# Four graph layers in one kernel: transposes moved from TensorE to DMA, and q and k packed through device memory

## The diff under test

- The transposed x: x is split into high and low first (`x_split`, ScalarE and GpSimd, now for layer 2 too), and each part is transposed by one DMA from SBUF to SBUF (`turn_x`, 128 x 1024 fp16). The transposes on TensorE and both evictions go.
- The exponentials: ScalarE makes the high part and GpSimd the low part in SBUF, and a DMA transposes both (`turn_e`, four per batch). The factor of 1024 moves into the exponential's bias.
- The destination terms: one set of 24 matmuls of two columns gives source and destination terms, and four TensorE transposes spread the destination column over a row. Before there were 24 matmuls of one column and six of 512 columns.
- q and k: one DMA per half stores the four parts to device memory, and six load them into the packed layout; before, twelve DMAs per half went from SBUF to SBUF.
- Nearly all slots of `WHEN` are new (not shown).

```diff
-                for g in range(4):
-                    for r in range(3):
-                        sp.dma_start(qkp[DH * r:DH * r + DH, :, 4 * c + g, :],
-                                     qk16[DH * g:DH * g + DH, c, blocks[r], :]).then_inc(packed[4 * c + g], 16)
+                sp.dma_start(qk_home[c].rearrange("k p n -> p k n"), qk16[:, c]).then_inc(qk_left[c], 16)
+                sp.wait_ge(qk_left[c], count(16, b + 1))
+                home = qk_home[c].rearrange("k (g d) n -> d k g n", d=DH)
+                for r in range(3):
+                    for w, k in enumerate(range(4)[blocks[r]]):
+                        sp.dma_start(qkp[DH * r:DH * r + DH, w, 4 * c:4 * c + 4, :],
+                                     home[:, k]).then_inc(packed[c], 16)
+
+            def turn_x(b, L, w):
+                sp.wait_ge((x_hi, x_lo)[w][L], count(1, b + 1))
+                sp.wait_ge(xT_used[L], count(2, b))
+                sp.dma_start_transpose(t_[L][:, w].rearrange("p t c n -> p (t c) n"),
+                                       x_split[L][:, w].rearrange("p t d -> p (t d)")).then_inc(x_turned[L], 16)
+
+            def turn_e(b, t):
+                sp.wait_ge(e_hi, count(NT, b, t + 1))
+                sp.wait_ge(e_lo, count(NT, b, t + 1))
+                sp.wait_ge(yo_done, count(2, b))
+                sp.dma_start_transpose(eT[:, :, :, P * t:P * t + P].rearrange("p w k q -> p (w k) q"),
+                                       e_split[:, t % 2].rearrange("p w n -> p (w n)")).then_inc(e_turned[t % 2], 16)
...
             def split_x(b, L):
                 pool.wait_ge(x_hi[L], count(1, b + 1))
-                pool.wait_ge(ax_done[L], count(NC, b))
-                pool.tensor_tensor(l_[L][:], res[L][:], h_[L][:], ALU.subtract).then_inc(x_lo[L], 1)
+                split_free(pool, b, L)
+                pool.tensor_tensor(x_split[L][:, 1], res[L][:], x_split[L][:, 0], ALU.subtract).then_inc(x_lo[L], 1)
+
+            def e_low(b, t):
+                pool.wait_ge(e_hi, count(NT, b, t + 1))
+                pool.wait_ge(e_turned[t % 2], count(32, b, 16 * (t // 2)))
+                pool.tensor_tensor(e_split[:, t % 2, 1, :], e[:, t % 2, :], e_split[:, t % 2, 0, :],
+                                   ALU.subtract).then_inc(e_lo, 1)
...
-            def xT_high(b, L, c):
-                act.activation(t_[L][:, 0, c, :], side_bank(f"t{L}", c)[:], ACT.Copy).then_inc(xT_hi[L], 1)
-            def eT_high(b, t):
-                act.activation(eT[:, 0, :, P * t:P * t + P],
-                               side_bank("ta", t)[:].rearrange("p (k q) -> p k q", k=NT),
-                               ACT.Copy, scale=ES).then_inc(eT_hi, 1)
+            def e_high(b, t):
+                act.wait_ge(e_ready, count(NT, b, t + 1))
+                act.wait_ge(e_turned[t % 2], count(32, b, 16 * (t // 2)))
+                act.activation(e_split[:, t % 2, 0, :], e[:, t % 2, :], ACT.Copy).then_inc(e_hi, 1)
...
-            def xT_low(b, L, c):
-                dve.tensor_tensor(t_[L][:, 1, c, :], side_bank(f"t{L}", c)[:], t_[L][:, 0, c, :],
-                                  ALU.subtract).then_inc(xT_lo[L], 1)
-            def eT_low(b, t):
-                dve.scalar_tensor_tensor(eT[:, 1, :, P * t:P * t + P],
-                                         side_bank("ta", t)[:].rearrange("p (k q) -> p k q", k=NT), ES,
-                                         eT[:, 0, :, P * t:P * t + P], ALU.mult, ALU.subtract).then_inc(eT_lo, 1)
+            def columns(b):
+                dve.tensor_scalar(scol[:], side_bank("s", 0)[:, 0:2 * NT].rearrange("p (t a) -> p t a", t=NT),
+                                  1.0 / (XS * WS), None, ALU.mult).then_inc(scol_ready, 1)
...
-            def transpose_x(b, L, c):
-                for t in range(NT):
-                    mm = pe.transpose(bank[:, P * t:P * t + P], res[L][:, t, P * c:P * c + P], ident[:])
-            def transpose_e(b, t):
-                for k in range(NT):
-                    mm = pe.transpose(bank[:, P * k:P * k + P], e[:, t % 2, P * k:P * k + P], ident[:])
-            def gat_dst(b):
-                pairs = [q for k in range(NC) for q in split_pairs(wab_h[:, 1, k, :], wab_l[:, 1, k, :],
-                                                                   t_[2][:, 0, k, :], t_[2][:, 1, k, :])]
-                product(bank[:], pairs).then_inc(db_done, 1)
+            def gat_cols(b):
                 for t in range(NT):
-                    pairs = [q for k in range(NC) for q in split_pairs(t_[2][:, 0, k, o], t_[2][:, 1, k, o],
-                                                                       wab_h[:, 0, k, 0:1], wab_l[:, 0, k, 0:1])]
-                    mm = product(bank[:, t:t + 1], pairs)
+                    pairs = [q for k in range(NC) for q in split_pairs(t_[2][:, 0, t, k, :], t_[2][:, 1, t, k, :],
+                                                                       wab_h[:, :, k], wab_l[:, :, k])]
+                    mm = product(bank[:, 2 * t:2 * t + 2], pairs)
                 mm.then_inc(s_col_done, 1)
+            def gat_spread(b):
+                for t in range(NT):
+                    mm = pe.transpose(bank[:, P * t:P * t + P], scol[:, t, 1:2].broadcast_to([P, P]), ident[:])
+                mm.then_inc(db_done, 1)
```

More of the change, by code:

```diff
@@ L17 @@
 WS = 1024.0
-ES = 1024.0
+LOG_ES = 6.931471805599453
 AXS = 4.0
@@ L27 @@
 UNIT = range(0, SLOTS, 16)
-SETUP_SLOTS = [16, 64, 128, 176, 224, 272, 320, 368, 416]
+SETUP_SLOTS = [16, 64, 128, 176, 224, 272, 368, 416]
 WHEN = {
[L30 to L36, removed]
[4 rows of a table removed]
[L41 to L53, removed]
[4 rows of a table removed]
-}
@@ L59 @@
-SIDE_STAGES = ["q", "k", "v", "r", "y0", "t1", "ax1", "mi1", "mj1", "t2", "db", "s", "wh", "ta", "yo", "t3", "ax3",
-               "mi3", "mj3"]
+    "sync": {"load_xt": [11], "pack": [436, 552], "load_xr": [763], "store": [2264], "turn_x1": [1198, 1344],
+             "turn_x2": [1513, 1568], "turn_e": [1583, 1653, 1674, 1701], "turn_x3": [1944, 1971]},
+    "gpsimd": {"scale_xt": [33], "split_xt": [107], "split_qk": [310, 421, 511, 541], "shift_xr": [1072], "split_x1":
+               [1332], "add_bias1": [1419], "split_x2": [1548], "split_x3": [1950], "add_bias3": [2039], "e_low":
+               [1761, 1767, 1784, 1796], "rsqrt": [1277, 1464, 1930, 2202]},
@@ new lines @@
+    "scalar": {"exp_scores": [519, 535, 551, 568, 583, 600, 616, 631, 647, 663, 679, 696, 711, 727, 743, 759, 775,
+               791, 807, 824, 840, 855, 871, 887, 903, 919, 936, 951, 967, 983, 999, 1015], "evict_pt": [573, 590,
+               605, 621, 637, 653, 669, 685, 701, 717, 733, 749, 765, 781, 797, 813, 829, 845, 861, 877, 893, 909,
+               925, 941, 957, 974, 989, 1005, 1021, 1037, 1053, 1069], "xt_high": [91], "qk_high": [258, 327, 352,
+               517], "v_evict": [599, 604], "r_evict": [973, 1104], "o_high": [1079, 1114], "x_high1": [1252],
+               "ax_high1": [1291, 1335], "x_high2": [1447], "exp_gat": [1639, 1644, 1686, 1706], "e_high": [1643,
+               1652, 1700, 1719], "wh_high": [1638, 1653], "x_high3": [1849], "ax_high3": [1912, 1958]},
@@ new lines @@
+    "vector": {"row_max": [512, 528, 544, 560, 576, 592, 609, 624, 640, 656, 672, 688, 704, 720, 736, 752, 768, 784,
+               800, 817, 833, 848, 865, 880, 896, 912, 928, 944, 960, 976, 992, 1008], "evict_qk": [163, 246, 317,
+               436], "sum_inverse": [949, 1059], "normalise": [1015, 1127], "o_low": [1108, 1135], "add_y0": [1163,
+               1186], "mean_var0": [1210], "apply0": [1237, 1259], "ax_low1": [1358, 1370], "add_mi1": [1376, 1383],
+               "add_mj1": [1400, 1402], "mean_var1": [1403], "apply1": [1436, 1439], "neighbour_max": [1586, 1599,
+               1603, 1614], "columns": [1547], "logit_max": [1625], "logits": [1645, 1649, 1671, 1704], "wh_low":
+               [1661, 1693], "add_yo": [1785, 1829], "mean_var2": [1839], "apply2": [1874, 1879], "ax_low3": [1970,
+               1977], "add_mi3": [1986, 2025], "add_mj3": [1991, 2051], "mean_var3": [2092], "apply3": [2259, 2321]},
@@ new lines @@
+    "tensor": {"scores": [512, 528, 544, 560, 576, 592, 608, 624, 640, 656, 672, 688, 704, 720, 736, 752, 770, 784,
+               800, 816, 833, 848, 865, 880, 896, 912, 928, 944, 960, 977, 992, 1008], "transpose_p": [594, 610, 626,
+               642, 658, 674, 690, 706, 722, 738, 754, 771, 786, 802, 818, 834, 850, 867, 882, 898, 914, 930, 946,
+               962, 978, 994, 1010, 1026, 1042, 1058, 1074, 1090], "times_v": [750, 769, 959, 987, 1031, 1103, 1121,
[3 rows of a table added]
+}
+SIDE_STAGES = ["q", "k", "v", "r", "y0", "ax1", "mi1", "mj1", "db", "s", "wh", "yo", "ax3", "mi3", "mj3"]
@@ L108, in build @@
         wa = sb("wa", [P, 2, NC], F32)
-        wab_h = sb("wab_h", [P, 2, NC, P], F16)
-        wab_l = sb("wab_l", [P, 2, NC, P], F16)
+        wab_h = sb("wab_h", [P, 2, NC], F16)
+        wab_l = sb("wab_l", [P, 2, NC], F16)
```

(123 more changed lines are left out.)

54 lines of the change are left out of this document (14 added, 40 removed), and 11 rows, old and new, of the table WHEN.

## What the kernel has to compute

```python
x = layernorm(x + mha(x, adj, Wq, bq, Wk, bk, Wv, bv, Wo, bo))   # 8 heads of 32, masked softmax
x = layernorm(x + neighbours(x, adj, W1, b1))
x = layernorm(x + gat(x, adj, W2, a_src, a_dst))
x = layernorm(x + neighbours(x, adj, W3, b3))

def neighbours(x, adj, W, b):
    mi, mj = x @ W[:, :D].T, x @ W[:, D:].T
    return deg[None, :, None] * (mi + b) + adj @ mj

def gat(x, adj, W, a_src, a_dst):
    Wh = x @ W
    l = (Wh @ a_src)[:, :, None] + (Wh @ a_dst)[:, None, :]
    l = where(adj == 0, -inf, leaky_relu(l, 0.2))
    return nan_to_num(softmax(l)) @ Wh
```

## Baseline

| | |
|---|---|
| median of three runs | 1257.8 us (1256.99 to 1258.31) |
| the profiled execution's own time | 1260.22 us |
| its span in the profile | 1258.4 us |
| busy: TensorE | 1196.4 us, 95% |
| busy: VectorE | 1108.7 us, 88% |
| busy: ScalarE | 944.5 us, 75% |
| busy: GpSimd | 404.9 us, 32% |
| chain that ended last | 89% TensorE |

### One profiled run, no edit

One profiled execution on the slowest core, in us unless ns is written; L12 is line 12 of the kernel. 1 busy time (PEld: TensorE's weight loads), 2 busy tenths in 40 slices (PEclk: granted clock), 3 DMA queues, 4 the chain that ended last, 5 costly groups with the idle time before them and its releaser, 6 DMA issues.

```text
span 1258.4 us, 30476 instructions
## 1 busy us (share of the span) xinstructions
PE 1196.4 (95%) x10208; PEld 864.9 (69%) x10208; DVE 1108.7 (88%) x2914; ACT 944.5 (75%) x2132; POOL 404.9 (32%) x327
## 2 busy tenths in 40 slices
PE   4899999999999999999999999999999999998875
PEld 1566777777777777777777777777777777776553
DVE  4968989989898999989899998989999898998764
ACT  4898978788787878778787878879787886976221
POOL 2123242342324234232423423242442324231312
PEclk8899999999999999999999999999999999999878
DMA  7122102121110212111121211112121111110001
GB/s 229 43 69 60 27 25 62 35 60 43 43 44 24 62 35 62 41 43 44 29 57 35 62 41 43 44 30 56 35 65 39 43 44 33 37 35 2 17 1 34
DMA packets 56760, 57.68 MB, mean 46 GB/s; under 512 B 7328, under 2 KB 51488, under 8 KB 56608
## 3 DMA queue, kind: packets, MB, share of 16 engines
q1 hardware_dynamic: 56608, 55.74, 16.4%
HBM read 22.15 MB, written 8.39 MB: 24 GB/s over the span
## 4 chain that ended last, share of the span: by engine, by line
PE 89%; DVE 4%; issue 2%; ACT 2%; POOL 0%; POOLq 0%; DVEq 0%; ACTq 0%
PE side_ps L944 46%; PE pt_ps L920 18%; PE o_ps L935 10%; PE s_ps L913 8%; PE side_ps L1004 4%; PE side_ps L1062 2%; DVE res L713 1%; PE side_ps L988 1%; ACT p L455 1%; DVE z L658 1%; ACT pT L464 0%; DVE res L806 0%; POOL x_l L405 0%; DVE o L681 0%; DVE ax L723 0%
## 5 line engine op out<-in xcount | busy, mean ns | idle before, releaser
L658 DVE CUSTOM_DVE_ANT_0 z<-s_ps,mask 128x512 f32<-128x512 f32 x512 | 342.0, 680 | 40.8 <-PE s_ps L913 20.3
L455 ACT ACTIVATE p<-z,nmax 128x512 f32<-128x512 f32 x512 | 371.9, 726 | 2.8 <-DVE nmax L658 2.8
L464 ACT ACTIVATE pT<-pt_ps 128x512 f32<-128x512 f32 x512 | 306.5, 599 | 58.9 <-PE pt_ps L920 54.8
L920 PE MATMUL pt_ps<-ident,p 128*128 128x128 f32 x2048 | 315.3, 277 | 2.6 <-ACT pT L464 2.4
L920 PEld LDWEIGHTS pt_ps<-ident,p 128*128 128x128 f32 x2048 | 243.0, 142 | 52.1 <-issue 24.2
L913 PE MATMUL s_ps<-qkp 96*128 96x512 f16 x512 | 197.0, 386 | 10.3 <-DVE nmax L658 7.0
L935 PE MATMUL o_ps<-pT,v 128*32 128x256 f32 x2048 | 133.6, 384 | 0.0
L392 POOL TENSOR_TENSOR qk<-qk 128x512 f16<-128x512 f32 x64 | 74.4, 1162 | 167.0 <-ACT qk L477 167.0
L713 DVE TENSOR_SCALAR res<-res,mv,rstd 128x256 f32<-128x256 f32 x256 | 117.7, 516 | 6.4 <-POOL rstd L417 6.3
L374 POOL TENSOR_TENSOR xt_l<-xt,xt_h 128x1024 f16<-128x1024 f32 x16 | 37.4, 2340 | 252.5 <-ACT xt_h L470 252.5
L405 POOL TENSOR_TENSOR x_l<-res,x_h 128x1024 f16<-128x1024 f32 x32 | 68.4, 2138 | 139.0 <-ACT x_h L501 139.0
(11 more groups left out here) (123 smaller groups left out, 2527.8 us busy)
## 6 DMA issues: line engine op xcount, KB each, us to landing
qkp<-qk SPq DMA_DIRECT2D x384, 64.0 KB, 2.0
xt<-xT SPq DMA_DIRECT2D x16, 512.0 KB, 3.9
xr<-x SPq DMA_DIRECT2D x16, 512.0 KB, 4.0
out<-res SPq DMA_DIRECT2D x16, 512.0 KB, 2.9
zm<-adj SPq DMA_DIRECT2D x1, 1024.0 KB, 8.6
eT<-adjT SPq DMA_DIRECT2D x1, 1024.0 KB, 10.7
pT<-wq SPq DMA_DIRECT2D x1, 256.0 KB, 2.7
pT<-wk SPq DMA_DIRECT2D x1, 256.0 KB, 2.9
```

The lines of the kernel that those rows point to most:

```text
L455: act.activation(p[:, u % RING, :], z[:, u % RING, :], ACT.Exp, bias=nmax[:, u:u + 1], scale=-1.0, accum_out=sum_p[:, sum_column(u):sum_co ...
L464: act.activation(pT[:, grp % 2, g, :, P * (t % 2):P * (t % 2) + P], pt_ps[u % 2][:].rearrange("p (k q) -> p k q", k=NT), ACT.Copy).then_in ...
L658: dve.tensor_tensor_reduce(z[:, u % RING, :], s_ps[u % 2][:], mask[:, t, :], -SCORE, -FAR, ALU.add, ALU.min, nmax[:, u:u + 1]).then_inc(z_ ...
L920: mm = pe.transpose(pt_ps[u % 2][:, P * k:P * k + P], p[:, u % RING, P * k:P * k + P], ident[:])
```

## A guess before measuring

The prediction took TensorE to bound the kernel where the change acts. It summed 1257.8 - 88 (TensorE work saved) + 15 (ends) + 4 (imperfect overlap) to about 1189 us, 8 times in 10 between 1165 and 1240.

## On the chip

The kernel now needs 0.87% more time.

The kernel after the change took 1268.91 us (median of 4 runs, 1267.95 to 1270.18), beside 1258.05 us before in the same comparison: a ratio of 1.0087, 95% interval 1.0070 to 1.0105. It is slower by almost 11 us. The forecast was 1189 us, faster.

The account below looks back on a forecast made before the run.

Parts of the forecast that it names:

- TensorE bounds the kernel, and loses 5.5 us per batch: Middle of the run: TensorE, busy 299.78 of 300.00 us, sheds transposes and wide matmuls; 88 us less over 16 batches.
- VectorE loses ten subtractions and gains only narrow work, so it stays below TensorE: Middle of the run: VectorE, busy 278.29 of 300.00 us against TensorE's 299.78, would not become the bound.
- GpSimd takes the new splits on an engine a third busy: Per batch: GpSimd gains one 2.1 us split of x and four splits of the exponentials, having room for them.
- 4 us for imperfect overlap: Whole kernel: 4 us added because pipelining would not hide all the new latency in the middle.
- 15 us for the ends: Head and tail together: 15 us added for latency of transposing DMAs and q and k's trip through device memory.
- The way to a slower time: a transposing DMA that holds the queue for 8 us: DMA queue: ten such DMAs take 80 us per batch and become the bound, near 1370 us; chance 14 in 100.
- The sign: Whole kernel: faster was given 0.83, within 0.2% 0.03, slower 0.14.

## Afterwards

### Why the prediction was wrong

The main cause: the change moves work to GpSimd, and moves older GpSimd operations to other moments, and GpSimd's two-input operations hold up VectorE's operations from SBUF to SBUF (scalings, copies and those with two inputs there). What such operations lasted beyond their usual time, the excess, rose from 43.5 to 138.1 us over the kernel. That rise of 94.6 us used up most of the 106.8 us of subtractions that VectorE lost. TensorE stood idle for about 23 of each 300 us; over 600 us its waits came to 47.5 us, and 34.7 of them were for VectorE. With every wide two-input GpSimd operation cut down to 64 columns from the second batch on, the changed kernel took 1173.79 us instead of 1268.91; the same cut in the kernel before brought only 16 us (1243.01). With the operations whole, but done in pieces of 128 columns, it took 1223.45 us although GpSimd was busy for longer (711.1 us instead of 521.1), and TensorE's waits for VectorE were gone.

The Trainium skill states the mechanism, on the page "SBUF — State Buffer", section "SBUF: two separate sides": VectorE and GpSimd share one pair of SBUF ports as an exclusive lock, which a VectorE operation takes if it runs in a two-port mode or has two inputs in SBUF; whichever engine starts first keeps it for the whole instruction, and the other is blocked. The trace agrees on the waiting: four operations that take 1.38 us alone took 4.20 us beside GpSimd operations of 2.36 and 1.21 us, and all 29 held-up scales of the logits ended 280 to 287 ns after the GpSimd operation beside them, whenever they had begun. Which mode an operation ran in, the profile does not show.

Point by point:

- *TensorE bounds the kernel, and loses 5.5 us per batch.* Right about the work, and not reached by the kernel as it is. With the short GpSimd operations, where TensorE was again busy for 300.00 us of the 300 from 600 us on, a batch took 67.95 us; before it took 73.1, and after the change 73.6.
- *VectorE loses ten subtractions and gains only narrow work, so it stays below TensorE.* This step failed. It took the durations of the remaining operations as fixed. They are not: the scale of the logits went from 480 to 1029 ns, the layer norm's from 516 to 639, the copy of the sums from 846 to 1197, with no change in shape. VectorE stayed at 1110.2 us busy (1108.7 before), and TensorE waited for it.
- *GpSimd takes the new splits on an engine a third busy.* True of its own time (32% to 41%), but the cost of a GpSimd operation was paid on another engine. Cutting down only the two added operations brought the kernel to 1209.54 us, so they cost about 59 us, their own latency included; of the excess of 138.1 us, 80.8 stood beside other operations, nearly all of them older ones in their new places.
- *4 us for imperfect overlap.* This is the term that stood for all such effects, and it was far too small: with the short GpSimd operations the time fell by 95 us. The first to the last score matmul took 1119.9 us before and 1133.4 after.
- *15 us for the ends.* Too much. The first score matmul came at 28.4 us instead of 23.7, behind the trip of q and k through device memory (in the first 140 us TensorE waited 8.3 us for those DMAs, 3.3 before). After the last one the kernel needed 104.6 us instead of 114.8; this stretch also holds part of the work that TensorE saves, and the two were not told apart.
- *The way to a slower time: a transposing DMA that holds the queue for 8 us.* It came out slower, but not by this way. These DMAs land after 3.1 to 4.1 us in the median, and with plain copies in their place the kernel took 1257.0 us. What did cost time on the queue was an order: with layer 1's second transpose issued ahead of the store and of the load of x, and all else as after the change, the kernel took 1247.03 us.

The sign could be read in the profile of before. The copy of the sums had a mean of 846 ns where undisturbed ones took 426, and 16 of 32 were held up; the layer norm's operation had 31 of 256 held up. TensorE, as the bound, hid most of those 43.5 us: with the GpSimd operations short, the kernel before gained 16.

How the last part splits is open. Between the pieces (1223.45 us) and the short operations (1173.79 us) lie 50 us; the pieces leave an excess of 35.3 us and make GpSimd's results later. With the pieces TensorE's waits between 300 and 900 us, 21.2 us, all ended with the transposing DMAs of the exponentials and of layer 1's x, and none with VectorE. How much of that is GpSimd's later results and how much the DMAs' own time, the runs do not show.

### What to carry to other kernels

Before work is given to GpSimd, look at what VectorE does at the same moments: a scaling, a copy or an operation with two inputs in SBUF, beside a long GpSimd operation, can wait for all of it, and that shows as a mean well above the group's usual duration, not as idle time. If the work must stay on GpSimd, short pieces cost it time but let VectorE in between (here 1223.45 us instead of 1268.91). When the bound is taken away from one engine, check that the next one keeps the durations that it had while its delays were hidden.

### What the hardware showed that was not expected

- A transposing DMA of 256 KB from SBUF to SBUF landed in 3.1 to 4.1 us in the median, a plain copy of the same bytes in 2.3 to 3.4 us.
- A held-up VectorE operation ended a fixed time after GpSimd's, whatever it had waited: 280 to 287 ns for the 29 scales of the logits, 147 to 153 ns for the 58 operations of the layer norm. GpSimd's one-input scaling of 1.05 us held up copies in the same way.
- GpSimd's split of 1024 columns took 2.15 us whole and 0.43 us for each of 8 pieces, 3.4 us in sum by the profile's spans; the kernel was faster with the slower way.
- VectorE's operations with one input in PSUM kept their times beside GpSimd (row maxima 680 and 683 ns), and so did the statistics that read SBUF (418 ns in both kernels); those held up were scalings, copies and operations with two inputs in SBUF.
